# Softmax loop of a graph network: chunks of 15 tiles in steps of 32 channels for chunks of 31 tiles in steps of 16

**Trace summary.** One profiled execution on the slowest core, in us unless ns is written; L12 is line 12 of the kernel. 1 busy time (PEld: TensorE's weight loads), 2 busy tenths in 40 slices (PEclk: granted clock), 3 DMA queues, 4 the chain that ended last, 5 costly groups with the idle time before them and its releaser, 6 DMA issues. The chain is left out here.

```text
span 4221.7 us, 41999 instructions
## 1 busy us (share of the span) xinstructions
PE 2259.9 (54%) x6940; PEld 1190.5 (28%) x6940; DVE 2710.8 (64%) x4198; ACT 1723.8 (41%) x1957; POOL 3159.9 (75%) x3324
## 2 busy tenths in 40 slices
PE   3777777777767776766623333333333333333345
PEld 1344444343433443433611111111111111111123
DVE  5555455545554544445547777877787777877896
ACT  2222222222222222222225555655565555655572
POOL 7777777777777777777777777777777777777775
PEclk8665676666666666555556665666666666666566
DMA  5445455544454454454134444444544444444452
GB/s 173 159 150 181 155 173 165 173 165 149 159 178 149 151 176 159 149 167 142 50 93 160 148 162 170 161 159 150 169 170 160 145 165 169 160 157 153 162 179 85
DMA packets 194922, 654.37 MB, mean 155 GB/s; under 512 B 72994, under 2 KB 78169, under 8 KB 180188
## 3 DMA queue, kind: packets, MB, share of 16 engines
q10 hardware_dynamic: 69641, 476.37, 30.2%
q0 software_dynamic: 106080, 162.38, 15.6%
q1 hardware_dynamic: 18931, 12.95, 1.0%
HBM read 379.26 MB, written 272.16 MB: 154 GB/s over the span
## 5 line engine op out<-in xcount | busy, mean ns | idle before, releaser
L970 POOL DMA_INDIRECT fetched<-tab,sources x1575 | 1490.0, 946 | 480.6 <-issue 480.6
L412 POOL DMA_INDIRECT h_src<-h_tab,sources x1566 | 1490.7, 952 | 477.9 <-issue 470.0
L1270 PE MATMUL zb_ps<-fetched,ident 128*128 128x496 f32 (+7 forms) x440 | 408.0, 1018 | 1026.3 <-DMA fetched<-tab,sources 1026.3
L446 PE MATMUL hw<-w_twice,soft 128*128 128x128 f32 x1612 | 522.6, 423 | 525.4 <-DVE msg L644 521.8
L619 DVE TENSOR_SCALAR zc<-z,b1h 128x512 f32<-128x512 f32 x248 | 161.4, 651 | 851.4 <-PE z L431 845.2
L446 PEld LDWEIGHTS hw<-w_twice,soft 128*128 128x128 f32 x1612 | 379.2, 291 | 896.7 <-issue 863.8
L516 ACT ACTIVATE lg<-zc 128x512 f32<-128x512 f32 x248 | 136.7, 551 | 1170.2 <-DVE zc L619 1029.2
L1135 DVE TENSOR_TENSOR_SCAN units<-mask,zb_ps 128x512 f32<-128x512 f32 (+7 forms) x220 | 255.6, 1162 | 403.2 <-PE zb_ps L1270 387.6
L448 PE MATMUL hw<-w_twice,edge 128*128 128x128 f32 x1612 | 467.3, 389 | 0.0
L1012 ACT ACTIVATE wt<-wt 128x496 f32<-128x496 f32 (+7 forms) x220 | 131.4, 597 | 767.2 <-DVE wt L1138 762.4
L1263 PE MATMUL zb_ps<-units,ident 128*128 128x496 f32 (+7 forms) x440 | 312.3, 803 | 243.1 <-DVE pw_ps L1139 237.3
(11 more groups left out here) (231 smaller groups left out, 3388.3 us busy)
## 6 DMA issues: line engine op xcount, KB each, us to landing
rbf<-in_rbf_t ACTq DMA_DIRECT2D x61, 1664.0 KB
s<-rows ACTq DMA_DIRECT2D x48, 1984.0 KB, 7.0
h_src<-h_tab SPq DMA_DIRECT2D x3840, 0.2 KB
fetched<-tab SPq DMA_DIRECT2D x3712, 0.5 KB
edge<-in_ef_t ACTq DMA_DIRECT2D x61, 832.0 KB, 7.9
s<-rows ACTq DMA_DIRECT2D x61, 832.0 KB, 4.5
v<-zeros ACTq DMA_DIRECT2D x61, 832.0 KB, 9.7
vin<-v ACTq DMA_DIRECT2D x48, 992.0 KB
```

What stands on the lines that cost most here:

```text
L412: nc.gpsimd.indirect_dma_start(g[k % 2][:, t, :], None, d.h1_tab, bass.IndirectOffsetOnAxis(m.sources[:, edge_at:edge_at + 1], 0)).then_in ...
L446: nc.tensor.matmul(out[:, at:at + P], soft[k % 2][:, col:col + P], m.w2_twice[:, :], start=(r == 0), stop=False, skip_group_check=True)
L970: nc.gpsimd.indirect_dma_start(g[k % G2][:, t, :], None, d.tab2, bass.IndirectOffsetOnAxis(m.sources[:, edge_at:edge_at + 1], 0)).then_inc ...
L1270: nc.tensor.matmul(out[:, :, 1:], m.ident[:, :], g[k % G2][:, 0:SIZES2[k], c].rearrange("p t c -> p c t"), start=False, stop=True, skip_gr ...
```

**Old kernel.**

| | before |
|---|---|
| time, median of 3 runs | 4213.47 us (4213.18 to 4214.17) |
| the profiled execution's own time | 4223.74 us |
| its span | 4221.7 us |
| GpSimd busy | 3159.9 us (75%) |
| VectorE busy | 2710.8 us (64%) |
| TensorE busy | 2259.9 us (54%) |
| ScalarE busy | 1723.8 us (41%) |
| HBM traffic | 379.26 MB read, 272.16 MB written |
| mean granted TensorE clock | 0.625 |

**Computes.**

```python
ef = jnp.concatenate([features[src], features[dst]], axis=-1)
att = jax.nn.relu(ef @ W_lin.T + b_lin)
mx = jax.ops.segment_max(att, dst, num_segments=n_nodes)
ex = jnp.exp(att - mx[dst])
den = jax.ops.segment_sum(ex, dst, num_segments=n_nodes)
alpha = ex / den[dst]
new_features = jax.ops.segment_sum(alpha * ef, dst, num_segments=n_nodes)
return new_features @ W_out.T + b_out
```

**Patch.** The chunk shrinks from 31 to 15 tiles, a step takes 32 channels instead of 16 (so a chunk has two steps instead of four), and the number of gather buffers goes from three to six. The chunk sizes at the end and the set of chunks with a tile fetched by SyncE change with it. In ScalarE's order the copies of both sums now lie between the two steps. The end of the phase gets memory of its own for three tensors that lay over others, and its arrival semaphores are shared with those of the first layer.

```diff
-K2 = 31
-SIZES2 = [K2] * 48 + [27, 23, 20, 17, 14, 12, 11]
+K2 = 15
+SIZES2 = [K2] * 103 + [14, 13, 12, 11, 9, 8]
...
-G2 = 3
+G2 = 6
...
-FETCHED2 = [k for k in range(CHUNKS2) if k % 5 in (1, 2, 4) and SIZES2[k] == K2]
-BLOCKS = 4
+FETCHED2 = [k for k in range(CHUNKS2) if k % 10 in (2, 5, 9) and SIZES2[k] == K2]
+BLOCKS = 2
 CB = C // BLOCKS
...
+def agg1_arrivals(n):
+
+    return SECTIONS[n][1] - SECTIONS[n][0] if n < len(SECTIONS) else 0
...
-        units = sb("units", [P, 8 * UNIT])
+        units = sb("units", [P, 8 * UNIT + NB * (P + 2 * C)])
...
-        ends = units[:, 0:NB * P].rearrange("p (b n) -> p b n", n=P)
-        nf = units[:, NB * P:NB * (P + C)].rearrange("p (b c) -> p b c", c=C)
-        res = rows[:, :, :].rearrange("p t c -> p (t c)")[:, 0:NB * C].rearrange("p (b c) -> p b c", c=C)
+        end = units[:, 8 * UNIT:]
+        ends = end[:, 0:NB * P].rearrange("p (b n) -> p b n", n=P)
+        nf = end[:, NB * P:NB * (P + C)].rearrange("p (b c) -> p b c", c=C)
+        res = end[:, NB * (P + C):NB * (P + 2 * C)].rearrange("p (b c) -> p b c", c=C)
...
                 if k:
                     sums_to_rows(k - 1, den, slice(0, C), s.den_copied)
+                    num_to_rows(k - 1)
                 weights(k, 1)
                 if k:
-                    num_to_rows(k - 1)
-                weights(k, 2)
-                if k:
                     max_to_rows(k - 1)
-                weights(k, 3)
...
-                dve.wait_ge(s.agg2_in[n], 16 * (b1 - b0))
+                dve.wait_ge(s.agg_in[n], 16 * (agg1_arrivals(n) + b1 - b0))
```

More of the change, by code:

```diff
@@ L980, in _ @@
                     nc.gpsimd.indirect_dma_start(agg[:, b, :], None, d.s2,
-                                                 bass.IndirectOffsetOnAxis(m.last_i[:, b:b + 1], 0)).then_inc(s.agg2_in[n], 16)
+                                                 bass.IndirectOffsetOnAxis(m.last_i[:, b:b + 1], 0)).then_inc(s.agg_in[n], 16)
         @block.scalar
@@ L1445, in __init__ @@
         self.found_ready = [sem(f"found_ready{q}") for q in range(2)]
-        self.agg2_in = [sem(f"agg2_in{n}") for n in range(len(END_SECTIONS))]
         self.x_in = [sem(f"x_in{n}") for n in range(len(SETUP_SECTIONS))]
-        self.agg_in = [sem(f"agg_in{n}") for n in range(len(SECTIONS))]
+        self.agg_in = [sem(f"agg_in{n}") for n in range(max(len(SECTIONS), len(END_SECTIONS)))]
 class Dram:
```

**Estimate beforehand.** The prediction took GpSimd's issue of gathers to bound the softmax loop. Its sum was 4213.5 - 2.5 (gathers) - 4.2 (tail) = 4206.8 us, range 4202.5 to 4211.5.

**After the run.** New time over old: 0.9983, so close to no change.

| | before | after |
|---|---|---|
| time, median of 20 runs | 4213.68 us (4212.28 to 4215.62) | 4206.58 us (4205.15 to 4208.64) |
| the profiled execution's own time | 4223.74 us | 4205.15 us |
| its span | 4221.7 us | 4203.2 us |
| VectorE busy | 2710.8 us (64%) | 2760.6 us (66%) |
| ScalarE busy | 1723.8 us (41%) | 1803.3 us (43%) |

The ratio is 0.9983, with a 95% interval of 0.9977 to 0.9989: 7.1 us less, between 4.6 and 9.7. The spans differ by 18.5 us, but the profiled execution of before was itself 10 us longer than that kernel's median, so a difference of two spans is no measure here; stretches of the same work are compared instead.

What follows compares the result with a forecast made beforehand.

Steps and rivals of the forecast that it cites:

- two gathers fewer: Softmax loop on GpSimd: fetched chunks go from 29 to 31, so 1573 gathers instead of 1575, 2.5 us less.
- the prediction's term for the way to the end: From the last gather's end to the last store's issue: 14.5 us instead of 18.7, 4.2 us less.
- the first fetched tiles landing late: Start of SyncE's fetches in the softmax loop: the first two tiles land a little late, absorbed by four spare chunks.
- the loop is bound by GpSimd's issue of gathers: Softmax loop: GpSimd waits only for its own issue, 1575 times, at 1.25 us a gather.
- the earlier start: SyncE's fetches in the softmax loop: six buffers let them start about five chunks early, and old waits shrink.
- VectorE keeps up: Softmax loop: two steps and the carry cost VectorE about 15.3 us; GpSimd needs 18.8 for 15 gathers, 17.5 for 14.
- The prediction's strongest case for a slower kernel: VectorE waits 4.5 us more per chunk, 19.8 against GpSimd's 18.1, adding about 185 us: 4390 us; slower had chance 0.10.
- the 63 us that the prediction took as a bound: SyncE's fetch of one tile in the softmax loop: at most 63 us, waits included, so three take 188 us.
- the 184 of ten chunks: Softmax loop: ten chunks take 184 us, against 188 for SyncE's three fetched tiles at its old rate.
- The old last chunk's four steps: End of the loop on VectorE: four steps of 192 columns cost 11.3 us; the new two of 288 cost 8 to 9.
- the 6.7 that were forecast: Total gain over the kernel: 2.5 us from the gathers and 4.2 us up to the last store's issue.

**Why the prediction was right.**

The prediction was 4206.8 us, and the kernel takes 4206.58. The main cause of the gain is the shorter way from the last gather to the end: 24.2 us from the last gather to the first gather of the stored sums before, 18.9 after, 5.3 us; the other part is two gathers fewer, 2.5 us. Together 7.8 us, against 7.1 measured (4.6 to 9.7). That the time was met within 0.3 us is partly luck: the gain is known only to about 2.5 us either way, and the prediction's term for the way to the end was 1.1 us too small. It also had the first fetched tiles landing late, which the trace doesn't show.

- That the loop is bound by GpSimd's issue of gathers was right. In both profiles nothing lies between two gathers but 0.3 us of issue, and with 20 more gathers the changed kernel's loop became 25.0 us longer, 1.25 us each. Chunk size and step width left the loop alone: it is 1963.7 us after the change, 1963.9 with steps of 16 channels in chunks of 15 tiles, and 1963.8 in a variant of the old kernel with 1573 gathers. The Trainium skill (Perfetto Trace Analysis, What "DMA-bound" means) names this case, a kernel bound by the issuing engine's own track while that is solid with DMA work. The trace agrees: one gather after another on GpSimd with 0.3 us between two in the loop, during which the DMA engines are busy 0.48 of the time.
- That two gathers fewer are worth 2.5 us was right in size. Its ground was told too simply: the count falls because SyncE fetches 31 tiles instead of 29, and SyncE must land them in time. In the old chunks of 31 tiles with three buffers the same 31 fetches did not pay. Added to the old pattern they cost 22.5 us, with TensorE waiting up to 38.6 us for fetched rows. Spread evenly they saved the gathers, but TensorE waited for fetched rows in 22 chunks, the last fetched chunk began 14.5 us later after its gathers than in the kernel before, and the tail grew to 29.8 us, for no gain in the time (ratio 0.9994 to 1.0012).
- What SyncE had to spare: in the kernel before it was done at 3966.1 us, and the chunk that needed its last rows began on TensorE at 3968.8: there was no room for more. The same holds along its loop: for 10 of the 29 tiles the last row was issued less than 5 us before the chunk's last gather ended. After the change SyncE is done at 3990.3 us, and that chunk begins at 4027.8, and for every tile but the first two the last row is issued 17 to 37 us before the chunk's last gather ends. Two things differ: the end without fetches is 67 tiles long instead of 124, so the last fetch is needed 66 us later, counted from the first gather; and, with six buffers of 15 and the fetched chunks never side by side, a fetch starts up to 90 us before its chunk's last gather ends instead of up to 80. No run tried one of these alone. The prediction named the earlier start, but not that the old chunks could not have taken the two tiles.
- That VectorE keeps up was right: 15.3 us forecast for a chunk, 15.25 in the trace, 3.75 us idle after it. The prediction's strongest case for a slower kernel, 4.5 us more of waits for ScalarE and TensorE in each chunk, did not show up: ScalarE's two copies between the steps fit beside VectorE's work.
- SyncE needs less for a tile than the 63 us that the prediction took as a bound, which still held waits: 54.5 us at the start (658 rows in 280.16 us), and 59.7 over the whole loop with its waits (1850.56 / 31), so three take 179 us, less than the 184 of ten chunks. The prediction also had the first two fetched tiles land a little late. The trace doesn't show it: their last rows were issued at 2190.1 and 2245.7 us, within 0.6 us of the end of their chunks' last gathers, and the chunks began on TensorE 3.1 and 2.3 us after those gathers, where chunks without a fetched tile begin 1.5 to 3.6 after theirs.
- The tail, the way from the last gather to the end, was right up to the last store: 14.5 us from the last gather to the store's issue were forecast, 14.6 measured, against 18.7 before. The old last chunk's four steps, taken as 11.3 us, last 11.6 in the trace. The sum stopped at the store, and this is where it missed: the tail was to become 4.2 us shorter and became 5.3 us shorter. Behind it the smaller store (8 tiles instead of 11) is followed by the next gather 2.9 us after its issue instead of 4.3, which the prediction did not count; this is most of why the parts add up to 7.8 and not to the 6.7 that were forecast. Both sums lie in the interval.
- Two runs show what carried the tail. With the last chunk sizes reordered so that a chunk of 14 comes last, the tail was 24.0 us and the time 4211.77, where the kernel before took 4214.84. With steps of 16 channels, and ScalarE's copies spread over them again, it was 21.8 us and 4209.06. So about half of the tail's gain goes with the wider step, which needs half as many instructions for a small chunk: with the narrow one VectorE came to the last chunk 6.6 us after the last gather instead of 4.1. The other half came with the smaller chunks, those at the end among them; the old kernel with only its end chunks made smaller was not tried.

The Trainium skill (DMA: Bandwidth & Descriptors, Issuing engines are not separate DMA queues) says that issuing DMAs from several engines at once saves only the sequencer's time to start them, usually small beside the DMA itself. The first half agrees with this case, where 20 tiles given back from SyncE to GpSimd cost 1.25 us each. The second does not carry over to it: the time to start them, 1.249 us a gather, is what the loop consists of.

**What to carry to other kernels.**

Where one engine issues DMAs one after another without waiting, as GpSimd here, finer chunks don't shorten the loop; look at what comes after its last issue, and make the last chunk small and its steps few. Work handed to a second issuer to lower the count pays only if its pieces land in time up to the last one: check when the second issuer is done against when its last piece is needed, since what is left of a lag when the loop ends is added to the time: of 14.5 us at the last fetched chunk 5.6 were left here. And before subtracting two spans, compare each profiled execution with its kernel's median.

**What the runs showed of the hardware.**

The distance of two gathers is not the same in every execution: 1.2511 us in the profile of before, whose execution took 4223.74 us against a median of 4213.68, and 1.2486 us in the profile after and in that of the old kernel with 31 fetches spread evenly. The first layer, which the change leaves alone, shows it too: from its first gather's start to its last one's 1967.4 us before (33.2 to 2000.6) and 1961.0 after (33.2 to 1994.2). So of the 18.5 us between the two spans 6.4 lie in the first layer's gathers and about 4.0 in the distance of the softmax gathers, and neither belongs to the change: the old kernel with 31 fetches spread evenly has the distance of the profile after, and its first softmax gather starts at 2145.3 us, against 2145.6 after and 2152.1 before. What makes an execution slower by this 0.2% was not tried.
